# A four-tap causal convolution: weights folded into four matrix products, against one product and taps on the vector engine

**Profile.** One profiled execution on the slowest core, in us unless ns is written; L12 is line 12 of the kernel. 1 busy time (PEld: TensorE's weight loads), 2 busy tenths in 40 slices (PEclk: granted clock), 3 DMA queues, 4 the chain that ended last, 5 costly groups with the idle time before them and its releaser, 6 DMA issues. The chain is left out here.

```text
span 6194.9 us, 97826 instructions
## 1 busy us (share of the span) xinstructions
PE 4939.9 (80%) x37576; PEld 2865.8 (46%) x37576; DVE 3600.0 (58%) x10890; ACT 1831.4 (30%) x2781; POOL 2176.3 (35%) x2704
## 2 busy tenths in 40 slices
PE   5979797979797888777878878788788787887883
PEld 3454545454545454443544535435445354453452
DVE  3655555555555555448467576485675755756654
ACT  2424242424242433333223122231231322312320
POOL 1323131313131313556235253261452523614425
PEclk9989898989899999887978978889789788887795
DMA  4000000000000000650000000000000000000000
GB/s 149 7 17 7 16 8 16 10 14 11 12 11 12 11 12 16 207 178 12 8 20 3 15 13 5 17 8 10 19 3 14 12 6 18 6 13 16 3 15 4
DMA packets 141920, 147.75 MB, mean 24 GB/s; under 512 B 31134, under 2 KB 125920, under 8 KB 140920
## 3 DMA queue, kind: packets, MB, share of 16 engines
q1 hardware_dynamic: 114280, 94.52, 5.2%
q0 software_dynamic: 18432, 37.79, 2.1%
q10 hardware_dynamic: 8736, 8.91, 0.4%
HBM read 70.68 MB, written 62.59 MB: 22 GB/s over the span
## 5 line engine op out<-in xcount | busy, mean ns | idle before, releaser
L795 DVE CUSTOM_DVE_ANT_0 twin<-twin,w_mask_row 128x512 f32<-128x512 f32 (+3 forms) x2048 | 953.9, 521 | 385.8 <-PE twin L1741 383.7
L1741 PE MATMUL twin<-arena 32*128 32x128 f32 (+3 forms) x4096 | 839.2, 537 | 56.9 <-DVE arena L795 28.7
L1759 PE MATMUL twin<-arena 32*128 32x128 f32 (+3 forms) x4096 | 798.6, 511 | 47.1 <-DVE arena L795 45.7
L1687 PE MATMUL twin<-w_ident_b 128*128 128x512 bf16 x1440 | 405.1, 432 | 389.2 <-DVE mv L755 161.5
L1427 ACT ACTIVATE arena<-twin 128x768 f32<-128x768 f32 (+1 forms) x544 | 477.8, 882 | 710.3 <-PE twin L1770 387.5
L1759 PEld LDWEIGHTS twin<-arena 32*128 32x128 f32 x4096 | 369.5, 209 | 495.9 <-issue 278.1
L698 POOL TENSOR_SCALAR ve<-mv 128x4 f32<-128x4 f32 x128 | 27.7, 216 | 1483.5 <-DVE mv L755 1483.0
L1741 PEld LDWEIGHTS twin<-arena 32*128 32x128 f32 x4096 | 376.4, 216 | 230.1 <-issue 127.3
L324 POOL DMA_INDIRECT got<-sorted_y,back x288 | 283.7, 985 | 502.9 <-ACT arena L1603 246.9
L316 POOL DMA_INDIRECT sorted_x<-got,w_mo_first_slots x288 | 282.4, 980 | 469.0 <-DVE ring L869 303.5
L1687 PEld LDWEIGHTS twin<-w_ident_b 128*128 128x128 bf16 x1440 | 141.5, 108 | 627.2 <-DVE mv L755 182.2
(11 more groups left out here) (441 smaller groups left out, 10130.2 us busy)
## 6 DMA issues: line engine op xcount, KB each, us to landing
sorted_y<-arena SPq DMA_DIRECT2D x96, 256.0 KB, 2.8
sorted_x<-zeros ACTq DMA_DIRECT2D x2, 4096.0 KB, 20.0
a<-sorted_x SPq DMA_DIRECT2D x64, 128.0 KB
b<-sorted_x SPq DMA_DIRECT2D x64, 128.0 KB, 2.5
hres<-sorted_x SPq DMA_DIRECT2D x64, 128.0 KB
sorted_x<-got,w_mo_first_slots POOLq DMA_INDIRECT x288
got<-sorted_y,back POOLq DMA_INDIRECT x288
x_out<-w_l_w SPq DMA_DIRECT2D x18, 256.0 KB, 2.3
```

What stands on the lines that cost most here:

```text
L795: last = dve.tensor_tensor_reduce(s[:, e, at:at + w], s[:, e, at:at + w], W["mask_row"][:, T - w:T], -1.0, 3e38, ALU.add, ALU.min, into)
L1687: pe.matmul(into, ident_b, ident_b.unsqueeze(1).broadcast_to([P, NT, P]), start=True, stop=True, skip_group_check=True)
L1741: last = pe.matmul(s[:, e, at:at + w], queries[r, P * i:P * (i + 1)], keys[r, 0:w], start=(at == 0), stop=True, skip_group_check=True)
L1759: last = pe.matmul(s[:, e, at:at + w], keys[r, P * m:P * (m + 1)], queries[r, P * m:T], start=(at == 0), stop=(tag == "l2"), skip_group_ch ...
```

**Timings so far.**

| what | before |
|---|---|
| time, median of 3 | 6196.49 us (6184.23 to 6204.28) |
| profiled execution | 6196.49 us, span 6194.9 us |
| mean granted clock of TensorE | 0.873 |
| busy: PE, PEld, DVE, ACT, POOL | 4939.9, 2865.8, 3600.0, 1831.4, 2176.3 us |
| products of the convolution (PE, L2189) | 512, 592 ns median |
| first and last of them | 3067.9 and 5957.6 us |

**Task.**

```
xn = rmsnorm(x, norm_w)
zxbcdt = jnp.einsum('bsd,ed->bse', xn, in_proj_w)
z = zxbcdt[..., :D_INNER]                       # D_INNER = 256
xBC = zxbcdt[..., D_INNER:D_INNER + CONV_DIM]   # CONV_DIM = 512
dt_raw = zxbcdt[..., D_INNER + CONV_DIM:]
xBC = jax.nn.silu(causal_dwconv(xBC, conv_w, conv_b))   # 4 taps, 3 zeros ahead of the first token
xh, Bm, Cm = ...                                # 256, 128 and 128 channels of xBC
dt = jax.nn.softplus(dt_raw + dt_bias)
y = ssd_scan(dt, xh, Bm, Cm, -jnp.exp(A_log)) + D * xh
out = einsum(rmsnorm(y * silu(z), gate_w), out_proj_w)
```

**Patch.** The setup no longer makes `taps_in`; the tap weights stay in memory as one number per channel and tap, where before they were spread over 128 partitions. TensorE makes one product per block of 128 channels. ScalarE copies it with the last tap as scale and the convolution's bias (`last_tap`), VectorE adds the three earlier taps in place, each shifted by 3, 2 and 1 tokens, and ScalarE then applies SiLU in place (`gate_x`). On each engine the loop over the two sequences is split: products, convolution and gate of both come first, and the running sums, transposes and the rest of both come after. TensorE gets 12 dummy products (two waits) between the two.

```diff
--- before.py
+++ after.py
@@ -68,7 +68,6 @@
         neg_a = sb("neg_a", [P, NH3])
         one_minus_mu = sb("one_minus_mu", [P, 2])
         minus_half = sb("minus_half", [P, NT])
-        taps_in = sb("taps_in", [P, TAPS, 4 * P])
 
 
         X = pair_sb("x", [P, NT, D])
@@ -175,8 +174,6 @@
                     of_head = slice(LAT * j, LAT * (j + 1))
                     dve.tensor_copy(absorbed_o[of_head], bank[2 + j % 2][of_head].rearrange("p (g d) -> p g d", g=HG))
                 dve.tensor_scalar(one_minus_mu[:], W["l0f_mu"], -1.0, 1.0, ALU.mult, ALU.add)
-                dve.tensor_tensor(taps_in[:], W["l3_cw"], W["l3_win"][:, DI:DI + 4 * P].unsqueeze(1).broadcast_to(
-                    [P, TAPS, 4 * P]), ALU.mult)
                 dve.wait_ge(setup["exp_a"], 1)
                 dve.tensor_scalar(neg_a[:], neg_a[:], -1.0, None, ALU.mult)
 
@@ -1263,7 +1260,18 @@
                                 done(dve.scalar_tensor_tensor(dt, dtr, 0.0, neg, ALU.max, ALU.add))
                                 dve.tensor_tensor(da, dt, neg_a[:].unsqueeze(1).broadcast_to([P, NT, NH3]),
                                                   ALU.mult).then_inc(sg["l3_da"], 1)
-
+                                for c in range(4):
+                                    dve.wait_ge(sg["l3_tap"], 4 * q + c + 1)
+                                    for k in range(PAD):
+                                        late = PAD - k
+                                        i = dve.scalar_tensor_tensor(ma_xc[q][:, c, late:], pb(q, c % 2)[:, 0:T - late],
+                                                                     W["l3_cw"][:, c, k:k + 1], ma_xc[q][:, c, late:],
+                                                                     ALU.mult, ALU.add)
+                                        if k < PAD - 1:
+                                            done(i)
+                                    i.then_inc(sg["l3_conv"], 1)
+                            for q in PAIR:
+                                sm = ma_sm[q]
                                 dve.wait_ge(sg["l3_cum_mm"], q + 1)
                                 dve.tensor_copy(sm[:, 4:6], pb(q, 3)[:, 16:48].rearrange("p (a b) -> p a b", a=2)
                                                 ).then_inc(sg["l3_cum"], 1)
@@ -1598,14 +1606,26 @@
                                 act.wait_ge(sg["l3_expdt"], q + 1)
                                 act.activation(ma_sm[q][:, 1], ma_sm[q][:, 10], ACT.Ln, bias=1.0).then_inc(sg["l3_ln"], 1)
                             for q in PAIR:
+                                def last_tap(c):
+                                    act.wait_ge(sg["l3_xb_mm"], 4 * q + c + 1)
+                                    act.activation(ma_xc[q][:, c], pb(q, c % 2), ACT.Identity, bias=W["l3_cb"][:, c:c + 1],
+                                                   scale=W["l3_cw"][:, c, PAD:TAPS]).then_inc(sg["l3_tap"], 1)
+
+                                def gate_x(c):
+                                    act.wait_ge(sg["l3_conv"], 4 * q + c + 1)
+                                    act.activation(ma_xc[q][:, c], ma_xc[q][:, c], ACT.Silu).then_inc(sg["l3_xc"], 1)
+
+                                last_tap(0)
+                                last_tap(1)
                                 for c in range(4):
-                                    act.wait_ge(sg["l3_xb_mm"], 4 * q + c + 1)
-                                    act.activation(ma_xc[q][:, c], pb(q, c % 2), ACT.Silu,
-                                                   bias=W["l3_cb"][:, c:c + 1]).then_inc(sg["l3_xc"], 1)
+                                    gate_x(c)
+                                    if c + 2 < 4:
+                                        last_tap(c + 2)
                                 for half in range(2):
                                     act.wait_ge(sg["l3_z_mm"], 2 * q + half + 1)
                                     act.activation(ma_z[q][:, 2 * half:2 * half + 2], pb3(q, 2, 2),
                                                    ACT.Silu).then_inc(sg["l3_z"], 1)
+                            for q in PAIR:
                                 sm = ma_sm[q]
                                 act.wait_ge(sg["l3_cum"], q + 1)
                                 act.activation(sm[:, 7:9], sm[:, 4:6], ACT.Exp)
@@ -2184,11 +2204,9 @@
 
                                 for c in range(4):
                                     if c >= 2:
-                                        pe.wait_ge(sg["l3_xc"], 4 * q + c - 1)
-                                    for k in range(TAPS):
-                                        i = pe.matmul(pb(q, c % 2), taps_in[:, k, c * P:(c + 1) * P], F[q][:, k:k + T],
-                                                      start=(k == 0), stop=(k == TAPS - 1))
-                                    i.then_inc(sg["l3_xb_mm"], 1)
+                                        pe.wait_ge(sg["l3_conv"], 4 * q + c - 1)
+                                    pe.matmul(pb(q, c % 2), W["l3_win"][:, DI + c * P:DI + (c + 1) * P], F[q][:, PAD:],
+                                              start=True, stop=True).then_inc(sg["l3_xb_mm"], 1)
                                 for half in range(2):
                                     if half:
                                         pe.wait_ge(sg["l3_z"], 2 * q + 1)
@@ -2197,6 +2215,8 @@
                                         i = pe.matmul(pb(q, 2)[:, u * DI:(u + 1) * DI], F[q][:, PAD + t * P:PAD + (t + 1) * P],
                                                       W["l3_win"][:, 0:DI], start=True, stop=True)
                                     i.then_inc(sg["l3_z_mm"], 1)
+                            keep_busy(pb(0, 2), ("l3_z", 2), ("l3_xc", 6))
+                            for q in PAIR:
                                 pe.wait_ge(sg["l3_da"], q + 1)
                                 da = ma_sm[q][:, 3]
                                 pe.matmul(pb(q, 3)[:, 16:32], W["tri"], da, start=True, stop=True)
@@ -2491,7 +2511,7 @@
     a["l2f_we"] = g["L2_ffn_expert_weights"].transpose(1, 0, 2).reshape(D, -1)
     a["l3_nw"] = col(g["L3_attn_norm_w"])
     a["l3_win"] = g["L3_attn_in_proj_w"].T
-    a["l3_cw"] = np.broadcast_to(g["L3_attn_conv_w"].T, (P, TAPS, 4 * P))
+    a["l3_cw"] = g["L3_attn_conv_w"].reshape(4, P, TAPS).transpose(1, 0, 2)
     a["l3_cb"] = col(g["L3_attn_conv_b"])
     a["l3_dtb"], a["l3_alog"] = rows(g["L3_attn_dt_bias"]), rows(g["L3_attn_A_log"])
     a["l3_d"] = rows(np.repeat(g["L3_attn_D_param"], HP3))
```

More of the change, by code:

```diff
@@ L2384 @@
 SLOT = {s: n for n, s in enumerate(SLOTS)}
-SETUP_ONLY = ("l3_cw", "l1_wq_t", "l1_wk_t", "l1_wv_t", "l1_wout")
+SETUP_ONLY = ("l1_wq_t", "l1_wk_t", "l1_wv_t", "l1_wout")
 EXPERTS_ONLY = ("mo_wd2",)
```

**After the run.** Change in run time: +0.78%.

The change makes the program slower by 0.8%: 6240.02 us median (6223.85 to 6252.54, six runs) against 6188.4 us (6184.23 to 6204.28, six runs). The ratio is 1.0078, with a 95% interval of 1.0056 to 1.0099, so about 48 us more. The profiled execution took 6226.76 us, with a span of 6225.1 us.

A forecast was written before the change was run, and what follows sets the result against it. VectorE was to bound each stage's first part: 1.9, 16.6, 4.5, 7 and 14.1 make 44 us against 44.4. Eight stages' 3 us and setup's 2.29 took 6196.5 to 6191; with some lost clock, 6194 us, range 6170 to 6222.

The forecast's parts named there:

- to the first combination: Start of a stage's first part: 1.9 us until the first result of ScalarE.
- combinations of the first sequence: VectorE's tap combinations in a stage's first part: 8.3 us a sequence, from 0.69 us per operation.
- gap between the sequences: Between both sequences' combinations: about 4.5 us for two gate activations, half a gate product, new input product and its activation.
- to the copy of the sums: After the combinations: about 7 us for activations, gate product and 12 dummy products before the sums can be copied.
- closing work of both: End of a stage's first part: VectorE's closing work, 7.0 us each sequence, 14.1 in all, after the combinations.
- The chain and what stands in it: A stage's first part: VectorE becomes the limit, closing work of both follows the combinations; 44 us against 44.4.
- the strongest way to a slower time: Gate products and dummies at low TensorE clock take up to twice as long: 3 to 4 us per stage, 6222 us.
- The window with a clock of 0.64: Profile window cited for TensorE running at a low clock when it idles between short products.
- The stage taken as typical: First part of a stage before the change: 44.4 us from the first tap product on, used for all 8 stages.
- The dummies: 12 dummy products before the sums are copied: 1.47 us for 6, with conditions that already hold by then.
- nothing moves: Everything outside the stages' first parts and the setup: no change in time.
- the 2.29 us that were counted: Setup: it loses 2.29 us of VectorE work, once.

**Why the prediction was wrong.**

**The main cause, as measured.** A stage's first part is here the stretch from the first scaled input on ScalarE to VectorE's first decay multiplication, and the chunk loop is what follows it. The change makes each of the eight first parts one chain: a product on TensorE, an activation on ScalarE, three combinations on VectorE, a SiLU and the next product, and after both sequences twelve dummy products and all closing work. Up to the copy of the sums TensorE waits 0.6 to 2.8 us again and again between short products, and its granted clock, read in the second of the eight stages, fell from 1.00 to 0.71 over the first part (it was at the lower of its two levels, 1.2 GHz, for 31 of 53 us). Since those products now stand in the chain, they cost up to twice as much each, and the twelve dummies took 4.6 us instead of 2.8. With 34 more products a stage that nobody reads put into those waits, and nothing else changed, the clock there was 0.96, the eight first parts took 375.6 us instead of 419.2 (before: 371.7), and the program took 6195.7 us, a ratio of 0.9998 to the kernel before (0.9979 to 1.0017), where the change had 1.0078 (1.0056 to 1.0099), each to runs of that kernel taken with it.

The low clock costs this only in the split order, in which the closing work of the first sequence no longer fills VectorE's waits. With the order put back and the dummies left out, at a clock just as low, the first parts took 378.9 us and the ratio was 1.0014.

The Trainium skill, TensorE: Matmul & The Clock Gate, section "A second HAM failure mode: psum-queue depth-cycling", tells of a kernel of bfloat16 products that cycles through PSUM banks, in which TensorE idles for short times between groups of products often enough that the clock swings between its two levels. The trace of the change agrees for its float32 products: 0.69 over the 38.8 us up to the copy of the sums, in which no wait of TensorE was longer than 2.8 us.

The prediction summed up a chain through VectorE, came to 44 us from the first product on against 44.4 before, and gave 6194 us with a range of 6170 to 6222. Counted from the first scaled input (3.0 us more), its terms against the second stage of the change and of the kernel with the 34 products a stage that hold the clock up:

| term | prediction | the change | with the clock held up |
|---|---|---|---|
| to the first combination | 4.9 us | 5.6 us | 4.9 us |
| combinations of the first sequence | 8.3 us | 9.8 us | 9.0 us |
| gap between the sequences | 4.5 us | 5.5 us | 4.0 us |
| combinations of the second | 8.3 us | 9.8 us | 9.0 us |
| to the copy of the sums | 7 us | 8.0 us | 5.3 us |
| closing work of both | 14.1 us | 14.5 us | 14.4 us |
| sum | 47.1 us | 53.3 us | 46.6 us |

- **The chain and what stands in it: right.** That VectorE would become the limit, that the first sequence's closing work would no longer lie under TensorE's products, and that the dummies' conditions hold before they are issued, is all in the trace. With the clock held up the sum is right within 0.5 us, but partly by luck: its combinations are 1.4 us too short and its stretch to the copy of the sums 1.7 us too long.
- **The clock: the step that failed.** The prediction summed the chain with all products at full clock (6191 us), added 3 us in all for lost clock, and kept a low clock that costs 3 to 4 us a stage as the strongest way to a slower time. It measured 6.6 us in the second stage (53.3 against 46.6) and 5.5 us a stage in the mean (419.2 - 375.6, by eight). It was the common case, not the exception: seven of eight first parts took 51.6 to 53.3 us, one 50.0 us, all at clocks of 0.71 to 0.83. The low clock cost more than the gate product and the dummies that were priced: it also delayed the input products, so that VectorE waited 0.3 to 0.8 us ahead of some of its combinations. The window with a clock of 0.64 from which the low clock was argued has TensorE busy for all of its 4.00 us, so it shows no short products with waits between them.
- **The cost of a combination: a smaller miss.** It was taken as 0.69 us from an operation with two tensor inputs, and 8.3 us is twelve times that with nothing added for gaps; with its per-channel scale it took 0.75 us. Twelve took 9.0 us in one piece, so 1.4 us more a stage.
- **The stage taken as typical: a smaller miss.** 44.4 us was read from the first stage, one of two that took 47.7 us from the scaled input, because TensorE was at its low clock for the first products. Six stages took 46.0 us. The comparison had up to 1.7 us a stage too much on the side of the kernel before.
- **The dummies: right at full clock only.** They were counted at 2.9 us; they took 2.75 us where the clock was held up and 4.6 us where it was low. With them taken away from the change the first parts fell by 29.5 us in all, and the program took 6202.36 us, a ratio of 1.0009 (0.9993 to 1.0024).
- **The order, which the prediction treated as given, is what exposes the chain.** With the one product a block and VectorE's taps kept, but the closing work of the first sequence put back between the two and the dummies left out, the program took 6206.72 us, a ratio of 1.0014 (0.9999 to 1.0029), with first parts of 378.9 us, at a clock as low as 0.74. With the kernel before given the split order and the dummies alone, it took 6251.65 us, 1.0076 (1.0048 to 1.0103). So moving the taps to VectorE costs little or nothing in either order, and the split with its dummies costs as much with the taps on TensorE, by another way: there VectorE stands idle for 34.2 us behind both sequences' products. Split order, dummies and low clock are not three losses to be added up: the low clock costs what it does because the order puts the products into the chain, and the dummies are the largest piece that it stretches.
- **Elsewhere "nothing moves": wrong in one place.** The chunk loops, whose instructions are the same, became 16.2 us shorter in all. In the second stage they ran at 0.86 of the clock before and at 0.95 after. Before, all of the low level lay in the loop's first 11 us (0.53, then 1.00), behind a wait of 3.8 us of TensorE; after, it lay mostly ahead of the loop (0.76 in the closing work, where TensorE waited 4.85 us), and the loop's first 5 us had 0.66. The setup gained 3.5 us, near the 2.29 us that were counted.

**What stays open.** First parts, chunk loops and setup add up to 47.5 - 16.2 - 3.5 = 28 us, the profiled spans differ by 30 us, and the medians by 52, or 48 by the ratio. That 28 and 30 lie close is chance, since code that is the same in both kernels also took other times: 10 us less ahead of the first stage (beyond the 3.5 us of the setup), and 12 us more from the first chunk loop's end on, without the later first parts and loops (2474.6 before, 2486.9 after; 2468 to 2494 in the six kernels profiled). The clock does not explain it: the first stage began at 3051 us in the change and at 3080 us with the 34 products a stage, behind the same code at a mean clock of 0.91 in both. So the profiled spans cannot carry the argument. Those of the kernel without dummies (an execution of 6225.48 us) and of the kernel with the 34 products (6216.12 us) are each the slowest of their ten runs, and it rests on the stages and on the medians. Where the last 20 us of the 48 lie is not located.

**What to carry to other kernels.**

When work leaves TensorE for a chain of other engines, price what is left on TensorE at half clock if it stands in that chain, and read the granted clock by stretch. Here 48 products fewer a stage made TensorE less busy, and the program slower. In this kernel two things helped: keep one sequence's closing work between the other's products, or fill TensorE's waits with products into a free bank. Put such fillers into waits that exist at that point: the 12 behind conditions that already held cost 3.7 us a stage.

**What was not expected of the hardware.**

- A combination `(a * scalar) + b` of 128x509 to 128x511 elements, float32, one input in PSUM, took 0.75 us, against 0.69 us for a product of two tensors of 128x512. ScalarE's Identity with a per-channel scale and bias took 0.78 us from PSUM, against 0.69 us for SiLU with a bias alone; SiLU from SBUF in place took 0.63 us.
- More products made a program faster: 34 more a stage without a reader, and the ratio to the kernel before went from 1.0078 to 0.9998.
- The same chunk loop ran at a clock of 0.86 behind 40.08 us of products in 46.04 us, at 0.95 behind 34.79 us in 53.27 us, and at 0.90 behind 31.65 us in 46.64 us. Busy time ahead of it does not explain all three. In each of them the low level lay at the loop's start (0.53 over 11 us, 0.66 over 5 us, 0.52 over 7 us) and the rest ran at 1.00; the starts follow waits of TensorE of 3.8 us before, and of 4.85 us in the closing work of the other two. What sets its length was not tried.
